# Relation rounds of a graph kernel: seven tiles of eight fetched from memory, the eighth looked up with masks on TensorE

### What does this kernel compute?

```python
def _L0_gnn_ref(x, edge_index, edge_attr, msg_w, msg_b, upd_w, upd_b):
    for l in range(3):
        m_in = jnp.concatenate([x[dst], x[src], edge_attr], axis=1)
        m = jax.nn.relu(m_in @ msg_w[l] + msg_b[l])
        agg = jax.ops.segment_sum(m, dst, num_segments=n)
        x = jax.nn.relu(jnp.concatenate([x, agg], axis=1) @ upd_w[l] + upd_b[l])
    return x

def _rgcn_layer(h, src, dst, etype, bases, coef, wself, bias):
    W = jnp.einsum('rb,bio->rio', coef, bases)          # 8 relations, 64 x 64 each
    hproj = jnp.einsum('ni,rio->rno', h, W)
    msgs = hproj[etype, src]
    agg = jax.ops.segment_sum(msgs, dst, num_segments=h.shape[0])
    return agg + h @ wself + bias

x = _layernorm(x + _L0_gnn_ref(x, ...))                 # 6250 nodes, 200000 edges sorted by dst
x = _layernorm(x + rgcn(rgcn(x)))                       # two relation layers
```

### What was edited?

A relation round fetches 7 tiles of a chunk. The eighth tile's node rows are found by masks, as in the message rounds, from the node features `h` split in three bfloat16 parts; TensorE turns the found rows (128 x 64), multiplies them with all eight relations' weights at once (128 x 512), and VectorE multiplies that with the one-hot of each edge's type and adds up the eight parts. A new loop, `rel_pipeline`, runs three stages of three successive chunks in one cycle: find the row of chunk t+1 and turn that of t (front), make the rows of chunk t-1 (mid), sum those of t-2 (back). `pre` is no longer double buffered in the relation rounds: `pre[0]` holds the rows, `pre[1]` the typed products. Ahead of each relation round `h` is split (`split_rows`), and it is kept in `b_rows` for that.

```diff
-    LAST = [min(max(-(-edges // P) - (NCH - BUFFERS + b) * TILES, 1), TILES) for b in range(BUFFERS)]
-    MSG_LAST = [min(n, FETCHED) for n in LAST]
+    LAST = [min(max(-(-edges // P) - (NCH - BUFFERS + b) * TILES, 1), FETCHED) for b in range(BUFFERS)]
     STEPS_HI = -(-NW // CANDIDATES)
...
+        is_type = places[:, :, :].rearrange("p q e -> p (q e)").bitcast(BF16)[:, 0:NCH * NR] \
+            .rearrange("p (c r) -> p c r", r=NR)
+        typed = apart[:, :, :].rearrange("p u e -> p (u e)").bitcast(F32).rearrange("p (r d) -> p r d", d=D)
+        x_hotT_f = x_hotT[:, :, :].rearrange("p u e -> p (u e)").bitcast(F32)
+        h_row, h_col = x_hotT_f[:, 0:D], x_hotT_f[0:D, D:D + P]
         lo_id = sb("lo_id", [P, STEPS_HI], I32)
...
         rel_ps = [T_ps[0], T_ps[1], pre[0][:, :]]
+        h_col_ps = step_ps[0][0:D, 0:P]
...
+        def rel_pipeline(eng, rnd, cycle, steps=(), settle=None):
+            STEPS = len(steps)
+            def at(i, k, front=True, mid=True, back=True, more=True):
+                t = 2 * i + k
+                cycle(rnd * NCH + t, rnd * PAIRS + i, k, t, front, mid, back, more)
+            def pair(i):
+                at(i, 0)
+                at(i, 1)
+            at(0, 0, mid=False, back=False)
+            at(0, 1, back=False)
+            if STEPS:
+                with eng.Fori(1, STEPS + 1) as i:
+                    pair(i)
+                with eng.Fori(1, NG) as g:
+                    with eng.Fori(g * SEG - SEG + STEPS + 1, g * SEG + 1) as i:
+                        pair(i)
+                    for x, step in enumerate(steps):
+                        i = g * SEG + 1 + x
+                        pair(i)
+                        with eng.If(flag(eng, ready_row[:, ds(g - 1, 1)], 1) > 0):
+                            if settle is not None:
+                                settle(rnd * NCH + 2 * i - 1, rnd * NCH + 2 * i)
+                            step(g - 1)
+            with eng.Fori((NG - 1) * SEG + STEPS + 1 if STEPS else 1, PAIRS - 1) as i:
+                pair(i)
+            at(PAIRS - 1, 0)
+            at(PAIRS - 1, 1, more=False)
+            at(PAIRS, 0, front=False, more=False)
+            at(PAIRS, 1, front=False, mid=False, more=False)
+            if STEPS:
+                if settle is not None:
+                    settle(rnd * NCH + NCH - 1, rnd * NCH + NCH - 1)
+                with eng.Fori(flag(eng, first_left[:, :], NG - 1), NG) as g:
+                    with eng.If(flag(eng, ready_row[:, ds(g, 1)], 1) < 1):
+                        for step in steps:
+                            step(g)
...
@@ -507,12 +574,12 @@
                     for b in range(BUFFERS):
                         gather(M, msg_table[l % 2], l, i, b, "z_done", FETCHED)
                 for b in range(BUFFERS):
-                    gather(M, msg_table[l % 2], l, QUADS - 1, b, "z_done", MSG_LAST[b])
+                    gather(M, msg_table[l % 2], l, QUADS - 1, b, "z_done", LAST[b])
             for r in range(RLAYERS):
                 pool.wait_ge(rel_stored, 16 * NW * (r + 1))
                 with pool.Fori(0, QUADS - 1) as i:
                     for b in range(BUFFERS):
-                        gather(R, rel_table[r % 2], r, i, b, "rows_taken")
+                        gather(R, rel_table[r % 2], r, i, b, "rows_taken", FETCHED)
                 for b in range(BUFFERS):
                     gather(R, rel_table[r % 2], r, QUADS - 1, b, "rows_taken", LAST[b])
...
             def split_rows(l):
-                act.wait_ge(msg_stored, 16 * NG * (l + 1))
+                if isinstance(l, int) and l >= LAYERS:
+                    act.wait_ge(h_kept, NG * (l - LAYERS + 1))
+                else:
+                    act.wait_ge(msg_stored, 16 * NG * (l + 1))
                 act.wait_ge(found_done, NCH * l + 1)
...
-            def rel_ahead(n, m, q, c, win):
-                pass
-
-            def rel_cycle(n, m, q, c, win):
-                rows = pre[q][:, :].rearrange("p (u d) -> p u d", d=D)
+            def copy_column(n):
+                act.wait_ge(h_turned, n + 1)
+                act.activation(h_col, h_col_ps, ACT.Copy).then_inc(h_col_copied, 1)
+            def copy_rows(n, q, c):
+                rows = pre[0][:, :].rearrange("p (u d) -> p u d", d=D)
                 act.wait_ge(R["rows_ready"], n + 1)
-                act.wait_ge(R["lo_done"], n + 1)
+                act.wait_ge(row_typed, n + 1)
+                act.wait_ge(R["lo_done"], n + 2)
                 act.activation(rows, gath[:, ds((c % BUFFERS) * TILES, TILES), :],
                                ACT.Copy).then_inc(R["rows_taken"], 1)
                 act.wait_ge(R["rows_taken"], n + BUFFERS + 1)
                 act.wait_ge(R["sums_done"], n + 1)
                 act.activation(m2[q][:, :, 0:D], rows, ACT.Copy).then_inc(R["hi_done"], 1)
+            def rel_cycle(n, m, q, t, front, mid, back, more):
+                if mid:
+                    copy_rows(n - 1, 1 - q, t - 1)
+                if front:
+                    copy_column(n)
...
+            def find_row(n, q):
+                pe.wait_ge(mask_built, n + 1)
+                pe.wait_ge(found_taken, n + 1)
+                find(q, range(STEPS_HI)).then_inc(found_done, 1)
             def msg_ahead(l, n, m, q, c, win):
                 w0, w1 = win[0]
                 pe.wait_ge(M["attr_loaded"][q], 16 * (m + 1))
                 pe.wait_ge(M["lo_done"], n + 1)
                 nc.tensor.matmul(pre[q][:, :], attr[q][:, :],
                                  w_e_diag[:, ds(l, 1), :].rearrange("p a d -> p (a d)"), start=True, stop=False)
-                pe.wait_ge(mask_built, n + 1)
-                pe.wait_ge(found_taken, n + 1)
-                find(q, range(STEPS_HI)).then_inc(found_done, 1)
+                find_row(n, q)
                 with pe.If(w0 < w1):
                     with pe.Fori(w0, w1) as w:
...
-            def rel_ahead(n, m, q, c, win):
-                pe.wait_ge(R["hot_built"], n + 1)
+            def turn_row(n):
+                pe.wait_ge(found_picked, LAYERS * NCH + n + 1)
                 carry_wait(pe)
+                nc.tensor.transpose(h_col_ps, h_row, ident_f[:, :]).then_inc(h_turned, 1)
+            def apply_types(r, n):
+                pe.wait_ge(h_col_copied, n + 1)
+                pe.wait_ge(typed_taken, n + 1)
+                nc.tensor.matmul(pre[1][:, :], h_col, w_rel[:, r, 0:NR * D], start=True, stop=True
+                                 ).then_inc(typed_done, 1)
+            def rel_cycle(r, n, m, q, t, front, mid, back, more):
+                if back:
+                    w0, w1 = windows(pe, t - 2, 1)
+                    pe.wait_ge(R["hot_built"], n - 1)
+                    carry_wait(pe)
+                    sums_cycle(R, visits_r)(n - 2, m, q, t - 2, {0: (w0, w1)})
+                if more:
+                    pe.wait_ge(mask_built, LAYERS * NCH + n + 2)
+                    pe.wait_ge(found_taken, LAYERS * NCH + n + 2)
+                    find(1 - q, range(0, FIND_FIRST))
+                if front:
+                    turn_row(n)
+                if more:
+                    find(1 - q, range(FIND_FIRST, STEPS_HI)).then_inc(found_done, 1)
+                if front:
+                    apply_types(r, n)
...
-            def pick(n, c):
+            def take_found(n, c):
                 dve.wait_ge(found_done, n + 2)
                 nc.vector.tensor_tensor(picked[:, :, :], found[:, 0:CANDIDATES * D].rearrange("p (w d) -> p w d", d=D),
                                         picks[:, ds(c, 1), :].rearrange("p a w -> p (a w)").unsqueeze(2)
                                         .to_broadcast([P, CANDIDATES, D]), ALU.mult).then_inc(found_taken, 1)
+            def add_found(n, to):
                 dve.wait_ge(found_taken, n + 2)
-                nc.vector.tensor_reduce(gath[:, ds((c % BUFFERS) * TILES + FETCHED, 1), :]
-                                        .rearrange("p a d -> p (a d)"),
-                                        picked[:, :, :].rearrange("p w d -> p d w"),
+                nc.vector.tensor_reduce(to, picked[:, :, :].rearrange("p w d -> p d w"),
                                         AX.X, ALU.add).then_inc(found_picked, 1)
-                dve.wait_ge(found_picked, n + 1)
+            def pick(n, c, to):
+                take_found(n, c)
+                add_found(n, to)
+            def last_row(c):
+                return gath[:, ds((c % BUFFERS) * TILES + FETCHED, 1), :].rearrange("p a d -> p (a d)")
...
+            nc.vector.tensor_copy(last_type[:, :], rel_sb[:, :].rearrange("p (c u) -> p c u", u=TILES)
+                                  [:, :, TILES - 1]).then_inc(types_set, 1)
+            dve.wait_ge(types_set, 1)
             nc.vector.scalar_tensor_tensor(rel_sb[:, :], src_sb[:, :], float(NR), rel_sb[:, :],
                                            ALU.mult, ALU.add).then_inc(rel_rows_made, 1)
             for q in range(2):
...
```

(162 more changed lines are left out.)

### What did one profiled run look like?

How to read it: one execution, slowest core, us unless ns; L and a number is a source line. 1 busy time by engine, 2 the same in 40 slices (tenths; PEclk the granted TensorE clock), 3 DMA queues, 4 the chain that set the end, 5 groups by cost and what they waited for, 6 DMA issues and landing times.

```text
span 9311.8 us, 175661 instructions
## 1 busy us (share of the span) xinstructions
PE 5651.2 (61%) x52500; PEld 4681.0 (50%) x52501; DVE 4884.5 (52%) x7675; ACT 2826.0 (30%) x3338; POOL 6851.8 (74%) x7245
## 2 busy tenths in 40 slices
PE   6888888789888888888888823332233222222222
PEld 5777777677777776666677622222222222222222
DVE  6777777677777677666677622222222232233332
ACT  3443444444444443344444311111111111111111
POOL 5777777677777776777777577777777677777776
PEclk9999999999999999999999955555555555555555
DMA  4333333233333332333333211111111111111111
GB/s 93 74 72 73 72 72 73 66 74 72 73 72 73 72 73 66 76 76 76 77 75 74 71 28 35 35 35 27 35 35 35 32 28 27 28 28 28 28 28 26
DMA packets 672261, 514.45 MB, mean 55 GB/s; under 512 B 315327, under 2 KB 468004, under 8 KB 671974
## 3 DMA queue, kind: packets, MB, share of 16 engines
q0 software_dynamic: 231360, 237.38, 13.6%
q1 hardware_dynamic: 401128, 243.21, 10.4%
q10 hardware_dynamic: 39648, 32.12, 1.0%
HBM read 477.83 MB, written 32.62 MB: 55 GB/s over the span
## 4 chain that ended last, share of the span: by engine, by line
POOL 52%; issue 21%; PE 20%; DVE 3%; DVEq 1%; ACT 1%; DMA 1%; POOLq 1%; ACTq 0%; SPq 0%
POOL gath L499 52%; PE found L729 11%; PE pre L739 2%; PE pre L712 2%; PE sums L720 2%; DVEq L360 1%; PE x_sums L720 1%; PE step_ps L839 1%; PE step_ps L781 0%; DMA gath<-msg_table,idx 0%; DVE mask L916 0%; DVE picked L923 0%; DVE hot L936 0%; PE step_ps L799 0%; PE step_ps L788 0%
## 5 line engine op out<-in xcount | busy, mean ns | idle before, releaser
L499 POOL DMA_INDIRECT gath<-msg_table,idx x4104 | 3897.0, 950 | 1407.5 <-issue 1309.4
L499 POOL DMA_INDIRECT gath<-rel_table,idx x3126 | 2952.0, 944 | 1032.8 <-issue 1031.3
L720 PE MATMUL sums<-m,hot 128*128 128x128 f32 x7840 | 1426.7, 340 | 2014.3 <-DVE m L1220 2006.3
L729 PEld LDWEIGHTS found<-b,mask 128*128 128x128 bf16 x22932 | 2232.8, 99 | 814.3 <-issue 534.1
L729 PE MATMUL found<-b,mask 128*128 128x256 bf16 (+1 forms) x22932 | 2532.9, 271 | 124.6 <-DVE picked L923 124.4
L720 PEld LDWEIGHTS sums<-m,hot 128*128 128x128 f32 x7840 | 1299.4, 251 | 2074.6 <-DVE m L1220 2030.2
L936 DVE TENSOR_TENSOR hot<-col_ps,dst_rel 128x1024 fp32r<-128x1024 f32 x980 | 1194.4, 1219 | 794.3 <-PE sums L720 772.0
L1220 DVE TENSOR_TENSOR m<-pre,m 128x512 fp32r<-128x512 f32 x392 | 270.9, 691 | 1641.6 <-ACT m L679 1641.1
L916 DVE TENSOR_TENSOR mask<-col_ps,row 128x1664 bf16<-128x1664 f32 x590 | 1109.3, 1880 | 0.0
L549 ACT ACTIVATE apart<-place,minus_place 128x1024 bf16<-128x1024 int16 x588 | 675.3, 1148 | 994.3 <-DMA place<-place_dram 844.2
L739 PE MATMUL pre<-w_e_diag,attr 128*128 (+1 forms) x1176 | 717.8, 695 | 419.9 <-issue 383.4
(11 more groups left out here) (120 smaller groups left out, 3166.9 us busy)
## 6 DMA issues: line engine op xcount, KB each, us to landing
place<-place_dram SPq DMA_DIRECT2D x588, 256.0 KB
gath<-msg_table,idx POOLq DMA_INDIRECT x4104
gath<-rel_table,idx POOLq DMA_INDIRECT x3126, 2.4
row<-row_dram SPq DMA_DIRECT2D x590, 64.0 KB
attr<-in_edge_attr SPq DMA_DIRECT2D x588, 64.0 KB
rel_table<-rel_buffer ACTq DMA_DIRECT2D x98, 256.0 KB
idx<-in_src SPq DMA_DIRECT2D x588, 4.0 KB
idx<-rel_sb SPq DMA_DIRECT2D x392, 4.0 KB
```

The source lines that it names most:

```text
L499: pool.indirect_dma_start(gath[:, b * TILES + u, :], None, table, bass.IndirectOffsetOnAxis(ap=idx[b][:, u:u + 1], axis=0)).then_inc(S["ga ...
L720: last = nc.tensor.matmul(to[:, 0:2 * D], hots[:, u, :], parts[:, u, :], start=u == 0, stop=u == TILES - 1)
L729: last = nc.tensor.matmul(found[:, 0:wins * D], mask[q][:, i, :], b3[:, k, CANDIDATES * i:CANDIDATES * i + wins, :].rearrange("p w d -> p ...
```

### How long did it take before?

| what | before |
|---|---|
| median of 3 runs | 9311.44 us (9310.0 to 9314.64) |
| the profiled execution | 9313.92 us, span 9311.8 us |
| busy PE / DVE / ACT / POOL, share of the span | 61% / 52% / 30% / 74% |
| indirect DMAs issued, message and relation rounds | 4104 and 3126 |
| chain that ended last | POOL 52%, issue 21%, PE 20% |

### What was expected?

The prediction took GpSimd's issue of indirect DMAs to bound the relation rounds: 9311 us less 497 us for 390 DMAs, plus 60 us for splitting, filling and draining, gives 8874 us. It predicted 8870 us, range 8810 to 9010.

### What happened to the run time?

The edit saved 5.1% of the run time.

| what | after |
|---|---|
| median of 4 runs | 8840.35 us (8838.93 to 8841.43) |
| ratio to before | 0.9493, 95% interval 0.9481 to 0.9505 |
| the profiled execution | span 8839.6 us (before 9311.8) |
| busy PE / DVE / ACT / POOL | 85% / 74% / 33% / 73% |
| chain that ended last | POOL 42%, PE 27%, issue 20% |

The kernel became 472 us shorter. These groups of the page after answer to the earlier trace rows; the columns are the same.

What follows compares the result with a forecast made beforehand.

Steps and rivals of the forecast that it cites:

- The price of one DMA: Relation rounds: each of GpSimd's 3126 indirect DMAs costs 1.274 us, idle time included, so 390 fewer save 497 us.
- 1.269 us a DMA in the message rounds: Message rounds, 7 DMAs a chunk: (3897.0 + 1309.4) / 4104 us each, so VectorE's heavier work does not slow GpSimd.
- The cost of splitting the node features and of filling and draining one more stage: At two relation round ends: 40 to 70 us, part covered by four chunks fetched ahead; 60 us in the sum.
- The work on TensorE: Relation rounds: lookup, sums, typed product, extra windows and turn take 7.3 us a chunk at a clock of 0.95.
- VectorE was put at 7.4 us: Relation rounds, per chunk: 6.2 us as in a message chunk, plus the sum of 512 elements, about 7.4 us.
- The slack: Relation rounds: TensorE's and VectorE's work fits under seven DMAs, 8.92 us a chunk, with 1.5 us to spare.
- The strongest way to slower: Relation rounds: clock stays 0.50, TensorE work doubles to some 14 us a chunk, ending at 10,800 us; held unlikely.

### Why was the prediction right, and where its terms were off?

The forecast was 8870 us, 8810 to 9010; the kernel took 8840.35 us. The main cause is as forecast: the relation rounds last as long as GpSimd needs to issue their indirect DMAs, and 390 of 3126 went away. With the eighth DMA put back beside the whole lookup the kernel took 9317.75 us, with the lookup and the split of the node features left out and the seven DMAs kept 8826.56 us. So the time follows the number of DMAs, and the lookup with the split costs 13.8 us.

- The price of one DMA was 2% too high. The forecast divided all of GpSimd's idle time in the relation rounds, 1031.3 us, among the DMAs, which gave 1.274 us and a gain of 497 us. That time held two stops at the starts of the rounds, 52.5 and 28.3 us, which do not go with the number of DMAs. From the first to the last DMA of a round the price is 1951.2 / 1563 = 1.248 us, and 390 of them are 487 us. The kernel with seven DMAs and no lookup bears this out: it was 9312.12 - 8826.56 = 485.6 us shorter than the kernel before. The forecast also took 1.269 us a DMA in the message rounds as a sign that VectorE's work does not slow GpSimd; that figure has the issue time alone (1309.4 of 1407.5 us idle) and leaves out 97.8 us in which GpSimd did wait for VectorE.
- The cost of splitting the node features and of filling and draining one more stage was the term mis-sized most: it was put at 60 us, and the traces of the kernel before and of the changed one leave 487 - 472 = 15 us for all of it. Some 10 us of these lie inside the two rounds (487 less the 236.2 and 240.5 us by which the rounds became shorter) and 4 at their ends. GpSimd starts a round with the DMAs of four chunks, 28 x 1.248 = 35 us, and the split runs beside them; it is covered but for one wait of 3.5 us for ScalarE in the first round, where the usual gap is 0.3. Without the split the kernel was only 4.5 us shorter. The stop between the rounds grew by 3.9 us; the chain of waits of the changed kernel shows how the last chunk ends (start, length, what):

```profile
7069.10 2.40 DMA gath<-rel_table,idx
7071.57 0.49 SPq L462
7072.11 3.21 DMA row<-row_dram
7075.35 0.36 DVE mask L1033
7075.82 1.34 issue
7077.15 0.69 DVE apart L1345
```

  In VectorE's order a mask of the next round stands ahead of the typed product of the last chunk, and its row is loaded only after the last DMA of the chunk before that one has landed (7071.50 us; the last chunk itself has three DMAs more). With the lookup left out the stop was 28.7 us again, so the lookup does make it longer; that it is this mask is read from the chain.
- The two errors pointed opposite ways, 10 us of gain too much and 45 us of cost too much, and left the sum, 8874 us, 34 us high; that it came as close as this is in part luck.
- The work on TensorE, estimated at 7.3 us a chunk, is there: 7.7 us busy a chunk (1409 of 1600 us, 88% of 7 x 1.248 = 8.74 us) at a clock of 0.90, and 7.3 us (92.6% of 7.9) at 0.95 in a kernel with five DMAs a chunk, where GpSimd no longer held it back. VectorE was put at 7.4 us and is 7.0 us busy (80%).
- The slack was put at 1.5 us and is 0.8 us. The forecast took the larger of two engines' sums as the length of the cycle. With two more DMAs a chunk taken away the kernel took 8531.06 us in one run, and the cycle stopped at 7.9 us with neither engine full (TensorE 92.6%, VectorE 87.7%). The chain of waits there suggests why: the row of a chunk goes from TensorE to VectorE, back to TensorE by ScalarE, and back to VectorE; what each hand-over costs was not tested. The step cost nothing here, since 8.74 us is longer, but it would count for the next such change.
- The strongest way to slower, a clock that stays at 0.50 and doubles TensorE's time, did not come: the clock was 0.90 in a stretch with TensorE 88% busy. Nor did the clock bring the gain: with the lookup left out the clock was 0.50 and the kernel still within 13.8 us, and with the eighth DMA put back the gain was absent at 0.85. The Trainium skill, in "TensorE: Matmul & The Clock Gate", section "What's actually happening", says that the low clock is the default state and activity releases it; the trace agrees, with 0.50 at 30% busy and 0.90 at 88%.

### What carries over to other kernels?

When one engine's issue of DMAs sets the time and the others idle, work moved to them is nearly free, up to the length of their common cycle: here some 6 us of TensorE's time and 4.6 us of VectorE's a chunk (mask 1.88, pick 0.42 and 0.58, typed product 0.68 and 1.02), with the split of the node features, cost 13.8 us in 8840. Take the price of one instruction from the first to the last of a stretch, not from totals that hold the stops between stretches. Measure the room under the limit by taking more of the limit away: busy shares said 7.5 us a chunk, and the kernel with five DMAs a chunk took 7.9.

### What did the runs show of the hardware that was not expected?

GpSimd's indirect DMAs get longer beside some VectorE instructions. In the changed kernel the first DMA of the first relation round took 3.34 us in place of 0.94, while VectorE ran the eight comparisons of types (bfloat16 in and out) over nearly the same time, as its timeline shows:

```profile
5358.34 3.63 DVE L1408 TENSOR_SCALAR places<-last_type 128x196 bf16<-128x196 bf16 x8
```

It was 3.35 and 3.38 us in the kernels without the lookup and without the split, which keep these comparisons. With five DMAs a chunk the comparisons ran from 5357.18 to 5360.82 us; this DMA happened to start 2.5 us into them, in place of 0.4, and it took 1.27 us:

```profile
5359.67 1.27 POOL L568 DMA_INDIRECT gath<-rel_table,idx  x1 [52.60 <-issue]
```

In all five kernels that have the comparisons the DMA ended 0.12 us after them, whenever it had started. So it is the comparisons that hold it up, as far as these times show; no run left out the comparisons alone.

The split of the node features, whose subtractions on VectorE read two tiles of SBUF, does the same on a smaller scale. In the changed kernel 28 DMAs ran beside one of the subtractions. The 14 that started 0.21 to 0.43 us into one took 1.00 to 1.23 us; the 14 that were running already or started within 0.04 us of its start took 0.94 to 0.95 us. The DMAs of both rounds were busy 2590.9 us with the split and 2587.5 us without, so this costs 3.4 us. The heavy work of the relation rounds (masks, hot, typed sums) does nothing of the kind, with a mean of 944 ns between 5800 and 6800 us. The Trainium skill, in "GPSIMD Engine Reference", section "Key points", says that GpSimd shares its SBUF interfaces with VectorE and that instructions of VectorE in a two-port mode or with two SBUF inputs contend with it; the trace agrees for the split, whose subtractions have two.

Over long stretches of the first relation round the mean granted clock lay between the two levels, 1.2 and 2.4 GHz: 0.85 with eight DMAs a chunk and TensorE 82% busy, 0.90 with seven and 88%, 0.95 with five and 93%. These are three kernels, and no rule is drawn from them.
